# A stack of attentions on eight cores: the scale of the quantised probabilities on GpSimd, under another order of stages

### What does this kernel compute?

```python
def _fq(x, delta, zp, n_bits):
    xi = _round_ste(x / delta) + zp
    xq = jnp.clip(xi, 0.0, 2.0 ** n_bits - 1.0)
    return (xq - zp) * delta
...
    sim = jnp.einsum('bhid,bhjd->bhij', _fq(q, dq, 128.0, 8), _fq(k, dk, 128.0, 8)) * SCALE
    attn = jax.nn.softmax(sim, axis=-1)
    out = jnp.einsum('bhij,bhjd->bhid', _fq(attn, dw, 0.0, 8), _fq(v, dv, 128.0, 8))
```

### What does the change do?

The small stage scale moves from VectorE to GpSimd, which then issues scale and weigh itself; the old GpSimd function `scale` is now called `weigh`. The numbers are computed as before.

```diff
             def scale(t, c, b):
+
+                a = PASSES[t]
+                hs = heads_slice(c)
+                pool.wait_ge(inv_found[b], NC * QUANTISED.index(a.index) + c + 1)
+                pool.tensor_scalar(prob_scale[b][:, hs], inv_sum[b][:, hs], d_inv[:, a.delta + 3:a.delta + 4], 0.0,
+                                   ALU.mult, ALU.max).then_inc(scale_found[b], 1)
+
+            def weigh(t, c, b):
                 a = PASSES[t]
                 hs = heads_slice(c)
                 pool.wait_ge(scale_found[b], len(WEIGHED) * QUANTISED.index(a.index) + c + 1)
```

The function `scale` of VectorE, with the same operation, is taken out. The whole SCHEDULE is replaced. It holds the same stages and the same number of warming products. Batch 0 around its first quantised softmax, before and after:

```diff
-0clamp0of2 1kof2 0max1of2 0exp0of2 0clamp1of2 1q_widen0of2 1vof2 0max2of2 0max3of2 1q_keep1of2 1k_roundof2 0invert0of2
-1v_roundof2 1k_spreadof2 1v_keepof2 0exp1of2 1k_partof2 1q_widen1of2 0clamp2of2 0scale0of2 1score0of2 1score1of2
-0weigh0of2 1max0of2 1max1of2 0exp2of2 0biasof2 0clamp3of2 1clamp0of2 0invert1of2 0scale1of2 1clamp1of2 0weigh1of2
-0round0of2 0exp3of2 0flip0of2 0invert2of2 0scale2of2 0churn1of2 0churn1of2 1max2of2 0weigh2of2 0churn1of2 0evac0of2
-0round1of2 1exp0of2 0values0of2 0invert3of2 1clamp2of2 0churn1of2 0flip1of2 0press3of2 0round2of2 0round3of2 0flip2of2
...
+0clamp0of2 1q_keep0of2 0max1of2 0exp0of2 1kof2 0clamp1of2 0max2of2 1q1of2 1q_widen0of2 1k_roundof2 1q_keep1of2
+1v_roundof2 1q_widen1of2 0clamp2of2 1k_spreadof2 1k_partof2 0invert0of2 1v_keepof2 0exp1of2 0scale0of2 0max3of2
+0weigh0of2 1score0of2 1score1of2 0clamp3of2 1max0of2 0exp2of2 0churn1of2 0invert1of2 1max1of2 0scale1of2 0weigh1of2
+1max2of2 1clamp0of2 0exp3of2 0invert2of2 0round0of2 0scale2of2 0round1of2 0flip0of2 0weigh2of2 0churn1of2 0churn1of2
+0evac0of2 0churn1of2 1exp0of2 1clamp1of2 0invert3of2 0round2of2 0flip1of2 0press3of2 0flip2of2 0round3of2 1exp1of2
...
```

More of the change, by code:

```diff
@@ L224 @@
 SCHEDULE = """
[L225 to L254, removed]
@@ L255 @@
-0v_keepof2 0q_widen1of2 1act_takeof2 1biasof2 1dve_takeof2 0score0of2 0score1of2 1q0of2 0max0of2 1q1of2 1q_keep0of2
-0clamp0of2 1kof2 0max1of2 0exp0of2 0clamp1of2 1q_widen0of2 1vof2 0max2of2 0max3of2 1q_keep1of2 1k_roundof2 0invert0of2
-1v_roundof2 1k_spreadof2 1v_keepof2 0exp1of2 1k_partof2 1q_widen1of2 0clamp2of2 0scale0of2 1score0of2 1score1of2
-0weigh0of2 1max0of2 1max1of2 0exp2of2 0biasof2 0clamp3of2 1clamp0of2 0invert1of2 0scale1of2 1clamp1of2 0weigh1of2
-0round0of2 0exp3of2 0flip0of2 0invert2of2 0scale2of2 0churn1of2 0churn1of2 1max2of2 0weigh2of2 0churn1of2 0evac0of2
@@ L280 @@
-0normof5 1sumof3 0turnof5 1kof5 1stats_nextof3 0act_takeof5 0dve_takeof5 1aggr_nextof3 0q0of5 1power_nextof3 0q1of5
-1normof4 0q_keep0of5 1turnof4 0q_keep1of5 1act_takeof4 1dve_takeof4 0score0of5 0score1of5 1gate0of4 0max0of5 0max1of5
-0exp0of5 0max2of5 1gate1of4 0exp1of5 1k_keep0of5 1k_keep1of5 0total0of5 0exp2of5 0total1of5 1up0of4 1gelu0of4 1up1of4
-1mix0of4 1gelu1of4 0inv_denom0of5 0max3of5 0spread0of5 1biasof4 1mix1of4 1down0of4 0biasof5 1mix2of4 1mix3of4 0exp3of5
-0total2of5 1down1of4 0total3of5 0inv_denom1of5 0flip0of5 1ff_sumof4 0flip1of5 0first0of5 1stats_nextof4 0flip2of5
@@ L285 @@
-1aggr_nextof4 0first1of5 0flip3of5 1power_nextof4 0first2of5 0values0of5 0spread1of5 1normof5 0first3of5 1turnof5
-0values1of5 1dve_takeof5 1act_takeof5 0values2of5 0spin0of5 1q0of5 0spin_keep0of5 1q1of5 0settle0of5 1q_keep0of5
-0spin1of5 1q_keep1of5 0values3of5 0spin_keep1of5 1score0of5 0settle1of5 1score1of5 0outof5 1max0of5 1max1of5 1exp0of5
-0sumof5 0stats_nextof5 1exp1of5 1flip0of5 0aggr_nextof5 1max2of5 0power_nextof5 1first0of5 1max3of5 1flip1of5 1exp2of5
-0normof6 1values0of5 1total0of5 0turnof6 1exp3of5 1total1of5 0biasof6 1flip2of5 0dve_takeof6 1first1of5 1inv_denom0of5
@@ L290 @@
-1total2of5 1flip3of5 1spread0of5 0act_takeof6 1biasof5 1values1of5 1total3of5 1first2of5 1spin0of5 0kof6
-1inv_denom1of5 1spin_keep0of5 1first3of5 1spread1of5 1settle0of5 1spin1of5 0k_keep0of6 1values2of5 1spin_keep1of5
-1values3of5 0k_keep1of6 0vof6 1settle1of5 1outof5 0v_keepof6 0q0of6 1sumof5 0q1of6 0q_keep0of6 1stats_nextof5
-0mask3of6 0mask0of6 0q_keep1of6 1aggr_nextof5 0mask1of6 1power_nextof5 0mask2of6 0score0of6 1normof6 1turnof6
-0score1of6 1dve_takeof6 1act_takeof6 1q0of6 0max0of6 1q1of6 1q_keep0of6 0clamp0of6 0max1of6 1vof6 0exp0of6 0max2of6
@@ L295 @@
-1kof6 1q_keep1of6 0clamp1of6 1v_keepof6 0exp1of6 0clamp2of6 0total0of6 1mask2of6 1mask3of6 1mask0of6 1k_keep0of6
-0flip0of6 0exp2of6 1k_keep1of6 0flip1of6 0max3of6 1mask1of6 0first0of6 0total1of6 1score0of6 0first1of6 1score1of6
-0clamp3of6 0total2of6 0exp3of6 0flip2of6 1max0of6 0first2of6 0inv_denom0of6 0flip3of6 1clamp0of6 0total3of6
-0spread0of6 1exp0of6 0spin0of6 0values0of6 0inv_denom1of6 0values1of6 1max1of6 0spread1of6 0values2of6 0spin_keep0of6
-0first3of6 0spin1of6 1clamp1of6 1max2of6 0spin_keep1of6 1max3of6 0values3of6 1exp1of6 1flip0of6 0settle0of6
@@ L300 @@
-0settle1of6 1clamp2of6 1clamp3of6 1first0of6 0outof6 1total0of6 1exp2of6 1total1of6 1values0of6 0sumof6 1flip1of6
-1exp3of6 1inv_denom0of6 0stats_nextof6 1flip2of6 0aggr_nextof6 1total2of6 0power_nextof6 1first1of6 1flip3of6
-1spread0of6 0normof7 1first2of6 1values1of6 1total3of6 1first3of6 1spin0of6 0turnof7 1inv_denom1of6 1spin_keep0of6
-1values2of6 1spread1of6 0act_takeof7 0dve_takeof7 1values3of6 1biasof6 1settle0of6 1spin1of6 0up0of7 1spin_keep1of6
-0biasof7 1settle1of6 1outof6 0gelu0of7 0up1of7 1sumof6 1stats_nextof6 1aggr_nextof6 1power_nextof6 0down0of7 1normof7
@@ L305 @@
-0gelu1of7 1turnof7 0down1of7 1dve_takeof7 1act_takeof7 1biasof7 1up0of7 0ff_sumof7 1up1of7 1gelu0of7 1down0of7
-1gelu1of7 1down1of7 1ff_sumof7
+1clearof0 0stats_ctxof0 0ctx_turnof0 0aggr_ctxof0 0square_ctxof0 0power_ctxof0 0stats_xof0 0ctx_keepof0 0aggr_xof0
+0square_xof0 0ctx_normof0 0power_xof0 0norm_turnof0 0clearof0 1restof0 0normof0 1restof0 0norm_keepof0 0turnof0
+0restof0 0restof0 0act_takeof0 0dve_takeof0 0q0of0 0kof0 1stats_ctxof0 0q_keep0of0 1aggr_ctxof0 0constsof0 0vof0
+1square_ctxof0 1stats_xof0 1power_ctxof0 0q1of0 0k_keep0of0 1ctx_normof0 0k_keep1of0 1norm_turnof0 0q_keep1of0
@@ new lines @@
+1ctx_turnof0 0v_keepof0 1norm_keepof0 0late_constsof0 0mask0of0 0score0of0 1ctx_keepof0 0score1of0 1aggr_xof0
+1mask_turnof0 1kof0 1square_xof0 0max0of0 1power_xof0 0clamp0of0 1vof0 1normof0 0exp0of0 1mask_keepof0 1k_keep0of0
+1turnof0 0max1of0 1act_takeof0 0clamp1of0 0max2of0 0exp1of0 1dve_takeof0 0max3of0 1q0of0 1q1of0 1v_keepof0 1q_keep0of0
+1k_keep1of0 0flip0of0 0clamp2of0 1q_keep1of0 0clamp3of0 0total0of0 0exp2of0 1mask0of0 1score0of0 0total1of0 1score1of0
+0exp3of0 0total2of0 0flip1of0 0flip2of0 0denom0of0 1max0of0 0first0of0 0flip3of0 0inv_denom0of0 0first1of0 0total3of0
@@ new lines @@
+0spread0of0 0values0of0 0first2of0 1max1of0 0values1of0 0first3of0 0spin0of0 0denom1of0 1clamp0of0 0values2of0
+0inv_denom1of0 0spin_keep0of0 1max2of0 1exp0of0 0spread1of0 0values3of0 0spin1of0 0vof1 1clamp1of0 1max3of0 1clamp2of0
+0settle0of0 0spin_keep1of0 1total0of0 1exp1of0 0kof1 0settle1of0 1exp2of0 0outof0 1total1of0 1flip0of0 1clamp3of0
+1denom0of0 1exp3of0 1inv_denom0of0 1flip1of0 0sumof0 1spread0of0 1flip2of0 0stats_postof0 1first0of0 0aggr_postof0
+1flip3of0 0square_postof0 1first1of0 1total2of0 0power_postof0 1values0of0 1first2of0 1total3of0 1values1of0
@@ new lines @@
+1first3of0 1spin0of0 1denom1of0 1values2of0 1spin_keep0of0 1inv_denom1of0 0postof0 1values3of0 1spread1of0 1spin1of0
+1settle0of0 0turnof1 0v_keepof1 1spin_keep1of0 1vof1 1settle1of0 0act_takeof1 0biasof1 0k_keep0of1 1outof0 0k_keep1of1
+0dve_takeof1 0q0of1 1sumof0 1kof1 0q_keep0of1 1stats_postof0 1aggr_postof0 0mask0of1 1square_postof0 0q1of1 1v_keepof1
+1power_postof0 0mask1of1 0mask3of1 1postof0 0q_keep1of1 1k_keep0of1 0mask2of1 1turnof1 1k_keep1of1 0score0of1
+1act_takeof1 1biasof1 1dve_takeof1 0score1of1 1q0of1 0max0of1 1q1of1 1q_keep0of1 0clamp0of1 0max1of1 1mask3of1
@@ new lines @@
+1mask1of1 1q_keep1of1 1mask0of1 0exp0of1 0clamp1of1 1mask2of1 0max2of1 1score0of1 0max3of1 1score1of1 0exp1of1
+0clamp2of1 0clamp3of1 0flip0of1 1max0of1 0exp2of1 0flip1of1 1max1of1 0evac0of1 0exp3of1 0flip2of1 1clamp0of1 1max2of1
+1exp0of1 1clamp1of1 0flip3of1 1clamp2of1 0evac1of1 0values0of1 0evac2of1 1exp1of1 0values1of1 1flip0of1 0evac3of1
+0values2of1 0lift0of1 1max3of1 0values3of1 1exp2of1 1flip1of1 1evac0of1 0back0of1 0lift1of1 1clamp3of1 1evac1of1
+1exp3of1 0back1of1 1flip2of1 0denom0of1 0denom1of1 0inv_denom0of1 0inv_denom1of1 1values0of1 0share0of1 1values1of1
@@ new lines @@
+0share1of1 1evac2of1 0attendof1 1lift0of1 1flip3of1 0att_keepof1 1values2of1 1evac3of1 0outof1 1values3of1 0sumof1
+1back0of1 1lift1of1 0stats_postof1 1denom0of1 1back1of1 0aggr_postof1 1restof2 1inv_denom0of1 0power_postof1
+1denom1of1 1inv_denom1of1 0gainof1 1share0of1 1share1of1 0postof1 1attendof1 0restof2 0restof2 0stats_nextof1
+1att_keepof1 0aggr_nextof1 1outof1 0power_nextof1 0normof2 1restof2 1sumof1 0turnof2 0act_takeof2 0dve_takeof2
+0biasof2 1stats_postof1 0kof2 1aggr_postof1 1gainof1 1power_postof1 0vof2 1postof1 0k_roundof2 1stats_nextof1 0q0of2
@@ new lines @@
```

(63 more changed lines are left out.)

### Where does the old version spend its time?

The page is one execution under the profiler, slowest core; times in us unless marked ns, Lnnn a source line. Parts: engine busy times, 40 slices in busy tenths (PEclk is TensorE's granted clock), DMA queues, the critical chain, the costliest instruction groups (busy, mean ns, idle before and its releaser), DMA issues.

```text
span 183.1 us, 3784 instructions; the slowest of 8 cores (177.2 to 183.1 us)
## 1 busy us (share of the span) xinstructions
PE 155.4 (85%) x1319; PEld 118.9 (65%) x1319; DVE 137.1 (75%) x428; ACT 116.1 (63%) x394; POOL 40.8 (22%) x66
## 2 busy tenths in 40 slices
PE   2589899998978908887668999999996999899994
PEld 1187668865746604674445987799863768569893
DVE  6356999789987989779998988685739759993200
ACT  0512989259813799935964990299649529996340
POOL 6220011230013144430631460203102210123200
PEclk9999999999999975579999999999999999999999
DMA  4758751619981619500000000000000000000000
GB/s 98 199 114 227 301 196 48 199 49 292 305 277 43 197 49 290 181 5 0 4 0 2 5 0 0 0 4 2 0 4 0 0 0 5 0 4 0 0 29 29
DMA packets 7306, 14.44 MB, mean 79 GB/s; under 512 B 1016, under 2 KB 5624, under 8 KB 6904
## 3 DMA queue, kind: packets, MB, share of 16 engines
q1 hardware_dynamic: 6704, 13.85, 24.7%
q10 hardware_dynamic: 584, 0.36, 0.9%
HBM read 13.95 MB, written 0.26 MB: 78 GB/s over the span
## 4 chain that ended last, share of the span: by engine, by line
PE 47%; DVE 22%; ACT 21%; DMA 4%; issue 3%; POOL 1%; SPq 0%
ACT prob L961 10%; PE ps L654 10%; PE ps L841 8%; PE ps L856 8%; ACT prob L958 6%; PE ps L824 5%; DMA weights<-in_attention_weights 4%; DVE neg_max_raw L1188 4%; PE ps L772 4%; PE ps L693 3%; PE ps L757 3%; PE ps L791 3%; DVE probT L1232 2%; PE ps L707 2%; DVE probT L1239 2%
## 5 line engine op out<-in xcount | busy, mean ns | idle before, releaser
L961 ACT ACTIVATE prob<-ps,neg_max 128x128 f32<-128x128 f32 x128 | 35.2, 418 | 3.3 <-DVE neg_max L1188 1.8
L958 ACT ACTIVATE prob<-ps,neg_max,d_score 128x128 f32<-128x128 f32 x64 | 28.3, 510 | 5.1 <-DVE neg_max L1197 5.1
L1188 DVE TENSOR_REDUCE neg_max_raw<-ps 128x4 f32<-128x512 f32 x40 | 26.5, 680 | 1.3 <-PE ps L757 1.0
L841 PE MATMUL ps<-hT,w 128*128 128x128 f32 x192 | 22.5, 276 | 0.5 <-ACT hT L934 0.5
L841 PEld LDWEIGHTS ps<-hT,w 128*128 128x128 f32 x192 | 22.0, 192 | 1.2 <-ACT hT L934 0.8
L772 PE MATMUL ps<-ident,prob 128*128 128x128 f32 x128 | 18.6, 280 | 3.4 <-ACT prob L961 3.2
L654 PE MATMUL ps<-hT,weights 128*128 128x128 f32 x128 | 18.6, 290 | 3.3 <-DMA weights<-in_attention_weights 2.1
L654 PEld LDWEIGHTS ps<-hT,weights 128*128 128x128 f32 x128 | 16.7, 200 | 5.2 <-issue 2.8
L1363 POOL TENSOR_TENSOR rstd<-moments,power 128x1 f32<-128x1 f32 x14 | 7.7, 550 | 55.2 <-DVE moments L1096 55.2
L772 PEld LDWEIGHTS ps<-ident,prob 128*128 128x128 f32 x128 | 13.9, 141 | 8.3 <-ACT prob L961 6.6
L1384 POOL TENSOR_TENSOR prob<-prob,prob_scale 128x512 f32<-128x512 f32 x12 | 13.3, 1110 | 22.1 <-DVE prob_scale L1212 21.9
(11 more groups left out here) (133 smaller groups left out, 283.0 us busy)
## 6 DMA issues: line engine op xcount, KB each, us to landing
weights<-in_attention_weights SPq DMA_DIRECT2D x5, 768.0 KB, 9.0
w<-in_L_xattn_ff_w SPq DMA_DIRECT2D x1, 2048.0 KB, 12.4
w<-in_L_xattn_w SPq DMA_DIRECT2D x2, 1024.0 KB, 11.2
rvec<-in_row_constants SPq DMA_DIRECT2D x1, 1664.0 KB, 9.2
weights<-in_attention_weights SPq DMA_DIRECT2D x48, 32.0 KB
w<-in_L_xattn_ff_w SPq DMA_DIRECT2D x1, 1024.0 KB, 17.9
...
prob<-in_ctx SPq DMA_DIRECT2D x2, 128.0 KB, 5.3
```

The source lines that it names most:

```text
L841: last = pe.matmul(dst[:, j * S:(j + 1) * S], w1[f.index][:, kt, c0:c0 + P], hT[b][:, kt, :], start=(kt == 0), stop=(kt == KT - 1))
L958: last = act.activation(prob[b][:, h, :], src, ACT.Exp, bias=bias, scale=d_score[:, i:i + 1], accum_out=sums[b][:, h:h + 1])
L961: last = act.activation(prob[b][:, h, :], src, ACT.Exp, bias=bias)
L1188: dve.tensor_reduce(dst[b][:, hs], heads_of(chunk_bank(b, c)), AX_X, ALU.max, negate=True).then_inc(done[b], 1)
```

### How fast was the old version?

| | |
|---|---|
| time, median of 3 runs | 183.96 us (183.81 to 184.6) |
| the profiled execution's own time; its span | 184.96 us; 183.1 us (core 0) |
| spans of the eight cores | 177.2 to 183.1 us |
| TensorE busy | 155.4 us (85%) |
| VectorE busy | 137.1 us (75%) |
| ScalarE busy | 116.1 us (63%) |
| GpSimd busy | 40.8 us (22%) |
| chain that ended last | PE 47%, DVE 22%, ACT 21%, DMA 4%, issue 3%, POOL 1% |
| GpSimd power, 128x1, L1363, mean of one | 550 ns |
| GpSimd copy, 128x128, L1391, mean of one | 291 ns |

### What happened to the run time?

The kernel now needs 1.2% more time.

The changed kernel took 186.53 us (median; 183.96 us before). The ratio is 1.0125, with a 95% interval from 1.0096 to 1.0154: slower by 1.25%.

What follows compares the result with a forecast made beforehand. It took VectorE as the fullest engine in passes 2 and 3, with the order as the larger unknown. 183.96 less 1.0 for the moved scale and 0.4 for the order gave 182.6 us, range 179.6 to 185.4 us.

Steps and rivals of the forecast that it cites:

- The gain of 1.0 us: Passes 2 and 3: 12 operations of 0.229 us leave VectorE; about half of 2.75 us on path, some 0.4 returned.
- The price on GpSimd: Passes 2 and 3: 0.29 to 0.55 us an operation on GpSimd, some 3.5 to 6.6 us more, which fit.
- The order: Mainly the thin stretch of pass 2: new order may shorten TensorE's fall to half clock on some cores, 0.4 us gained.
- The early warming product: Ahead of batch 0's first transposes of pass 2: probably doesn't prevent the clock's fall, may shorten it; 0.4 us counted.
- The way to the other side: New order moves TensorE's gaps, slowest core at half clock again or longer: 185.8 us; slower by over 0.5%: chance 0.21.

### Why was the prediction wrong?

It foresaw 182.6 us, slightly faster than the 183.96 us of before; the kernel took 186.53 us, above the range of 179.6 to 185.4 us and on the other side.

**The gain of 1.0 us was the step that failed.** It was said that VectorE is the fullest engine in passes 2 and 3, that 12 operations of 0.229 us leave it, and that half of these 2.75 us lie on the path, less 0.4 us for GpSimd: 1.0 us gained. On the slowest core of before VectorE is the fullest from 80 to 100 us. From 60 to 80 us, in pass 2, it is not: ScalarE was busy 9.00 us of the first ten against 8.66, and TensorE 8.84 of the next ten against 7.94. With the new order in both kernels, moving the scale brought the end of pass 2 of batch 0 forward by only 0.1 us (20.1 us against 20.2, and 21.2 against 21.3). With the old order in both it cost time: it made the kernel 1.33% slower (187.55 us against 185.04). VectorE's instruction did not merely occupy time: its place in VectorE's queue held GpSimd's weighing back until VectorE was at work that doesn't collide with it. Freed of that, the weighing began 1.3 us sooner and caught VectorE's two casts of batch 1's values, which took 1.64 us together instead of 0.36. Making GpSimd wait for those casts brought pass 2 of batch 0 from 22.2 to 22.5 us down to 21.4 or 21.5, on cores with the same time at half clock, where it had taken 21.1 us. The whole kernel then had a ratio of 1.0067, though on another chip and with an interval (1.0038 to 1.0097) that overlaps that of 1.0133 (1.0082 to 1.0184).

**The price on GpSimd was about right for one instruction, wrong for the chain.** A scale was put at 0.29 to 0.55 us; it took 0.31 us as a rule and up to 0.63. But the same engine weighs, so a scale now waits behind the weighing of the chunk before. GpSimd's timeline on core 2 of the changed kernel, pass 3:

```profile
84.56 0.31 POOL L1377 TENSOR_SCALAR prob_scale<-inv_sum,d_inv 128x4 f32<-128x4 f32 x1
84.95 1.04 POOL L1384 TENSOR_TENSOR prob<-prob,prob_scale 128x512 f32<-128x512 f32 x1
86.00 0.54 POOL L1377 TENSOR_SCALAR prob_scale<-inv_sum,d_inv 128x4 f32<-128x4 f32 x1
86.63 1.04 POOL L1384 TENSOR_TENSOR prob<-prob,prob_scale 128x512 f32<-128x512 f32 x1
```

The second scale starts as the first weighing ends, and the next weighing begins 0.63 us behind it. With the same order and the scale on VectorE, pass 3 of batch 0 ended 10.4 us behind pass 2 of batch 1; with the scale on GpSimd, 10.7 us.

**The order was expected to give 0.4 us and gave nothing that can be measured.** With the order alone the ratio was 1.0023 and, on a second chip, 1.0021 (0.9985 to 1.0056). It starts sooner (the mean over the cores of the time to the first row maximum was 15.4 us before, 14.5 and 14.8 in the two profiles of the order alone), takes 1.3 us more in passes 0 and 1, and 0.9 to 1.1 less in pass 2 of batch 1, and 0.2 and 0.3 us more in pass 3 of batch 0 and in the last passes. The early warming product was not tested by itself. All 16 traced cores of the order alone still fell to half clock in pass 2, for 3.4 to 10.3 us at first, against 3.4 to 13.7 us on the eight cores of before.

**The way to the other side was named and underrated.** It was said that the slowest core could stay at half clock longer, giving 185.8 us, and slower by over 0.5% was given a chance of 0.21. It did stay longer: TensorE of the slowest core was at 1.2 GHz from 67 to 84 us, against 67 to 80 us before. But it was put down to the order, and with the order alone it was rare: 2 of 168 cores had a mean clock of 0.953 to 0.955, against 11 of 72 with the scale on GpSimd too. The two kernels were not timed side by side, and on one chip 4 more cores of the order alone had 0.947 or 0.948, where cores also fell to half clock near the end.

**The main cause of the measured outcome is the move of the scale to GpSimd.** It costs about 1% in either order. In the old order it made the ratio 1.0133. The new order by itself had 1.0023 and, on a second chip, 1.0021; with the scale on GpSimd as well it had 1.0125 and, measured again, 1.0091. How it costs differs. In the old order about half of it is the collision with the casts, by the ratio of 1.0067 that was left when GpSimd waited for them, and a further 0.2 to 0.6 us stood in pass 3 of the two batches; the rest is open. The new order avoids that collision. There the queue on GpSimd costs some 0.2 to 0.3 us in pass 3, the last passes take 0.2 us more, and the greater part, up to 2 us on the slowest core, is pass 2 of batch 1 at half clock (11.5 us against 9.5 with the order alone). What counts is where the stretch at half clock lies: 10.2 us of it left pass 2 of batch 1 at 9.8 us where it ended at 78.5 us, and at 11.3 us, in the kernel with more warming products, where it ended at 82.7 us. Why TensorE stays at 1.2 GHz there is open. Some idle time of TensorE moved into its burst of transposes, but another core with the same idle time was at full clock again after 3.4 us. With 16 more warming products in both kernels they stayed 0.8% apart (186.00 us against 184.48), so warming didn't remove the difference. It isn't a lower clock on average either: the cores' mean clock was then 0.984 with the change and 0.982 without.
